# A feature-interaction kernel: Gram products in half-bank stretches, layers 2 and 3 one pair later

### Which function is being tuned?

```python
e = jnp.stack([tbl_f[ids[:, f]] for f in range(26)], axis=1)        # 2048 x 26 x 128
combined = jnp.concatenate([r_dense_features[:, None, :], e], axis=1)
interactions = jnp.einsum('bfd,bgd->bfg', combined, combined)       # 27 x 27 a sample
z = jnp.concatenate([r_dense_features, interactions[:, iu0, iu1]], axis=1)   # above the diagonal
h = jnp.concatenate([z, r_dense_features], axis=1)                  # 2048 x 607
h = jnp.maximum(h @ W_top1 + b_top1, 0.0)                           # 512
h = jnp.maximum(h @ W_top2 + b_top2, 0.0)                           # 256
y = h @ W_top3                                                      # 1
```

### What was edited?

Nothing is computed differently; instructions are reordered on three engines. On TensorE a bank of Gram products is made in two halves (`eighth`, 16 instructions each), and other work stands between the halves. In the first half of a pair these are selections 0 and 1, turns 1 and 2, both blocks of layer 2 and layer 3 of pair i-2, which stood in the second half of pair i-1 before. In the second half each of the first four turns is followed by half a bank, a block of layer 1 and half a bank. ScalarE evicts in the new order, with the first three selections behind all Gram products of the pair before. VectorE does `relu2` and `result` of pair i-2 between one-hot matrices 3, 4 and 5 of pair i. The first pair keeps its order, the last gets layer 2 into its second half.

```diff
@@ -357,26 +357,30 @@
                                        stop=(c == VC - 1 and part is low))
                 mm.then_inc(s_sel, 1)
 
-            def gram(i, a, banks):
+            def gram(i, a, banks, halves=(0, 1)):
 
                 t = 2 * i + a
-                if 0 in banks:
+                if 0 in banks and 0 in halves:
 
                     pe.wait_ge(s_feats, NQ * (t + 1))
                     pe.wait_ge(s_fsel, SEL * (i + 1))
                     pe.wait_ge(s_fdense, t + 1)
                 for b in banks:
                     n = NG * t + b
-                    if not (isinstance(n, int) and n < 2):
+                    if 0 in halves and not (isinstance(n, int) and n < 2):
 
                         pe.wait_ge(s_prods, n - 1)
-                    for k in range(GB):
+                    for k in [GB // 2 * h + k for h in halves for k in range(GB // 2)]:
                         for tile in range(COLS):
                             js = slice(EACH * tile, EACH * tile + EACH)
                             group = feats[a][:, GB * b + k, js, :].rearrange("d j f -> d (j f)")
                             mm = pe.matmul(p_gram[b % 2][WIDE * tile:WIDE * tile + BLK, BLKC * k:BLKC * k + BLKC], group,
                                            feats[a][:, GB * b + k, js, 1:C], start=True, stop=True)
-                    mm.then_inc(s_gram, 1)
+                    if 1 in halves:
+                        mm.then_inc(s_gram, 1)
+
+            def eighth(i, a, p):
+                gram(i, a, (p // 2,), (p % 2,))
 
 
 
@@ -450,44 +454,71 @@
 
             both = slice(0, PAIR)
 
-            def pair(i, first=False, second=False, last=False):
-
-                if second:
-                    gram(0, 1, range(NG))
+            def first_pair():
+
                 for q in range(NQ):
-                    if first:
-                        for k in selections(q, first, second):
-                            select(i, k, first, second)
-                    turn(i, 0, q, first)
-                    if q < 2 and not (first or second):
-                        gram(i - 1, 1, range(NH * q, NH * q + (NH + 1) // 2))
-                        if q == 0:
-                            select(i, 0)
-                        gram(i - 1, 1, range(NH * q + (NH + 1) // 2, NH * q + NH))
-                    for k in selections(q, first, second) if not first else ():
-                        select(i, k, first, second)
-
-                if second:
-                    pe.wait_ge(s_weights, 112)
-                    pe.wait_ge(s_wdense, 1)
-                    pe.wait_ge(s_dense, 32)
+                    for k in selections(q, True, False):
+                        select(0, k, first=True)
+                    turn(0, 0, q, first=True)
                 for q in range(NQ):
-                    turn(i, 1, q, first)
+                    turn(0, 1, q, first=True)
                     if q < 2:
-                        for m in range(2 * q, 2 * q + 2):
-                            if not first:
-                                layer1(i - 1, m, first=second)
-                            gram(i, 0, range(NH * m // 2, NH * (m + 1) // 2))
-                    if first and q < EARLY:
+                        gram(0, 0, range(NH * q, NH * q + NH))
                         select(1, q, second=True)
-                    if q in (2, 3) and not first:
-                        layer2(i - 1, both, (q - 2,))
-                    if q == NQ - 1 and not (first or last):
-                        layer3(i - 1, both)
+
+            def second_pair():
+
+                gram(0, 1, range(NG))
+                for q in range(NQ):
+                    turn(1, 0, q)
+                    for k in selections(q, False, True):
+                        select(1, k, second=True)
+                pe.wait_ge(s_weights, 112)
+                pe.wait_ge(s_wdense, 1)
+                pe.wait_ge(s_dense, 32)
+                second_half(1, first=True)
+
+            def second_half(i, first=False, last=False):
+
+                for q in range(NQ):
+                    if last and q == NQ - 1:
+                        layer2(i - 1, both, (0,))
+                    turn(i, 1, q)
+                    if q < M1:
+                        eighth(i, 0, 2 * q)
+                        layer1(i - 1, q, first=first)
+                        eighth(i, 0, 2 * q + 1)
+                if last:
+                    layer2(i - 1, both, (1,))
+
+            def pair(i, last=False):
+
+                turn(i, 0, 0)
+                eighth(i - 1, 1, 0)
+                select(i, 0)
+                eighth(i - 1, 1, 1)
+                layer2(i - 2, both, (0,))
+                eighth(i - 1, 1, 2)
+                select(i, 1)
+                eighth(i - 1, 1, 3)
+                layer2(i - 2, both, (1,))
+                eighth(i - 1, 1, 4)
+                turn(i, 0, 1)
+                eighth(i - 1, 1, 5)
+                layer3(i - 2, both)
+                eighth(i - 1, 1, 6)
+                turn(i, 0, 2)
+                eighth(i - 1, 1, 7)
+                select(i, 2)
+                for q in range(3, NQ):
+                    turn(i, 0, q)
+                    for k in range(3 * q - 6, 3 * q - 3):
+                        select(i, k)
+                second_half(i, last=last)
 
             pe.wait_ge(s_ident, 1)
-            pair(0, first=True)
-            pair(1, second=True)
+            first_pair()
+            second_pair()
             with pe.Fori(2, NP - 1) as i:
                 pair(i)
             pair(NP - 1, last=True)
@@ -557,41 +588,67 @@
                     nc.scalar.activation(prods[a][0:RISE, :, GB * b:GB * b + GB], src, ACT.Copy)\
                       .then_inc(s_prods, 1)
 
-            def pair(i, first=False, second=False):
-
-                if not first:
-                    act.wait_ge(s_gram, NG * (2 * i - 1))
-                keep_dense(i, 0)
-                if second:
-                    keep_prods(0, 1, range(NG), first=True)
+            def first_pair():
+
+                keep_dense(0, 0)
                 for q in range(NQ):
-                    if first:
-                        for k in selections(q, first, second):
-                            if k + 2 < SEL:
-                                high_bits(k + 2)
-                            keep_selected(i, k, first)
-                    keep(i, 0, q, first)
-                    if not (first or second) and q < 2:
-                        keep_prods(i - 1, 1, range(NH * q, NH * q + NH))
-                    if second and q == 0:
+                    for k in selections(q, True, False):
+                        if k + 2 < SEL:
+                            high_bits(k + 2)
+                        keep_selected(0, k, first=True)
+                    keep(0, 0, q, first=True)
+                keep_dense(0, 1)
+                for q in range(NQ):
+                    keep(0, 1, q, first=True)
+                    if q < 2:
+                        keep_prods(0, 0, range(NH * q, NH * q + NH), first=True)
+
+            def second_pair():
+
+                act.wait_ge(s_gram, NG)
+                keep_dense(1, 0)
+                keep_prods(0, 1, range(NG), first=True)
+                for q in range(NQ):
+                    keep(1, 0, q)
+                    if q == 0:
                         for k in range(EARLY):
-                            keep_selected(i, k)
-                    if q == 1 and not (first or second):
-                        keep_selected(i, 0)
-                    for k in selections(q, first, second) if not first else ():
-                        keep_selected(i, k, first)
+                            keep_selected(1, k)
+                    for k in selections(q, False, True):
+                        keep_selected(1, k)
+                second_half(1)
+
+            def second_half(i):
+
                 keep_dense(i, 1)
                 for q in range(NQ):
-                    keep(i, 1, q, first)
-                    if q < 2:
-                        keep_prods(i, 0, range(NH * q, NH * q + NH), first=first)
+                    keep(i, 1, q)
+                    if q < NG:
+                        keep_prods(i, 0, (q,))
+
+            def pair(i):
+
+                act.wait_ge(s_gram, NG * (2 * i - 1))
+                keep_dense(i, 0)
+                keep(i, 0, 0)
+                keep_prods(i - 1, 1, (0, 1))
+                keep(i, 0, 1)
+                keep_prods(i - 1, 1, (2,))
+                keep(i, 0, 2)
+                keep_prods(i - 1, 1, (3,))
+                for k in range(3):
+                    keep_selected(i, k)
+                for q in range(3, NQ):
+                    keep(i, 0, q)
+                    for k in range(3 * q - 6, 3 * q - 3):
+                        keep_selected(i, k)
+                second_half(i)
 
             for k in range(2):
                 high_bits(k)
             act.wait_ge(s_dense, 16)
-            pair(0, first=True)
```

(13 more changed lines are left out.)

### What did one profiled run look like?

The page is one execution under the profiler, slowest core; times in us unless marked ns, Lnnn a source line. Parts: engine busy times, 40 slices in busy tenths (PEclk is TensorE's granted clock), DMA queues, the critical chain, the costliest instruction groups (busy, mean ns, idle before and its releaser), DMA issues.

```text
span 547.1 us, 9642 instructions
## 1 busy us (share of the span) xinstructions
PE 397.0 (73%) x3968; PEld 349.1 (64%) x3968; DVE 208.2 (38%) x156; ACT 163.5 (30%) x314; POOL 257.4 (47%) x278
## 2 busy tenths in 40 slices
PE   0700686378783888857986798848986788869997
PEld 0700675378562786636975687737965677759887
DVE  5602974115131362223622372413623262338112
ACT  1200451243321233312332253212422243325330
POOL 6774455636465254642556555552556555620000
PEclk9955878668896799957999799957999799979999
DMA  8921621762143131422215141431215131312021
GB/s 232 273 56 29 190 69 34 200 139 74 36 98 97 31 75 31 100 95 45 64 36 155 34 91 38 91 103 36 69 38 153 36 88 42 65 25 54 2 49 32
DMA packets 62754, 43.87 MB, mean 80 GB/s; under 512 B 51313, under 2 KB 55240, under 8 KB 61836
## 3 DMA queue, kind: packets, MB, share of 16 engines
q1 hardware_dynamic: 52468, 25.48, 18.5%
q0 software_dynamic: 8704, 17.84, 12.3%
q10 hardware_dynamic: 1560, 0.24, 0.3%
HBM read 37.78 MB, written 5.76 MB: 80 GB/s over the span
## 4 chain that ended last, share of the span: by engine, by line
PE 58%; issue 17%; another core or an unknown queue 12%; DVE 7%; ACT 3%; DMA 2%; ACTq 0%; SPq 0%; DVEq 0%
PE p_sel L355 26%; PE p_gram L377 13%; PE p_mlp L398 6%; PE p_turn L336 5%; PE p_mlp L435 4%; PE p_mlp L392 2%; DVE onehot L643 2%; ACT feats L542 2%; DVE low L623 2%; DVE p_gram L614 2%; PE p_mlp L447 1%; DMA ids_all<-in_ids_t 1%; DMA square<-prods 1%; DVE h L653 1%
## 5 line engine op out<-in xcount | busy, mean ns | idle before, releaser
L308 POOL DMA_INDIRECT rows<-in_table,index x272 | 256.8, 944 | 225.5 <-PE p_turn L336 119.5
L643 DVE TENSOR_TENSOR onehot<-ids_all,p_rows 128x2048 fp32r<-128x2048 int32 x72 | 162.8, 2282 | 174.8 <-PE p_sel L355 107.7
L355 PE MATMUL p_sel<-onehot,high 125*128 125x256 f32 x576 | 169.0, 323 | 77.7 <-DVE low L623 44.5
L355 PEld LDWEIGHTS p_sel<-onehot,high 125*128 125x128 f32 x576 | 126.4, 219 | 87.2 <-issue 86.1
L355 PE MATMUL p_sel<-onehot,low 125*128 125x256 f32 x576 | 163.4, 313 | 12.7 <-issue 12.1
L355 PEld LDWEIGHTS p_sel<-onehot,low 125*128 125x128 f32 x576 | 127.4, 221 | 16.5 <-issue 16.4
L377 PE MATMUL p_gram<-feats 128*54 128x52 f32 x2048 | 83.3, 229 | 47.4 <-issue 43.4
L377 PEld LDWEIGHTS p_gram<-feats 128*54 128x54 f32 x2048 | 70.3, 142 | 68.0 <-issue 64.1
L521 ACT ACTIVATE feats<-p_turn 128x512 f32<-128x512 f32 (+1 forms) x80 | 79.6, 1000 | 60.7 <-remote 40.1
L557 ACT ACTIVATE prods<-p_gram 118x416 f32<-118x416 f32 x64 | 33.2, 521 | 165.1 <-remote 122.3
L542 ACT ACTIVATE feats<-p_sel 128x128 f32<-128x128 f32 x144 | 45.4, 441 | 109.6 <-PE p_sel L355 63.0
(11 more groups left out here) (29 smaller groups left out, 87.5 us busy)
## 6 DMA issues: line engine op xcount, KB each, us to landing
ids_all<-in_ids_t SPq DMA_DIRECT2D x7, 1152.0 KB
square<-prods SPq DMA_DIRECT2D x62, 87.8 KB
rows<-in_table,index POOLq DMA_INDIRECT x272
prods<-in_table SPq DMA_DIRECT2D x9, 448.0 KB
pairs<-square SPq DMA_DIRECT2D x14, 117.0 KB
dense<-in_x_t SPq DMA_DIRECT2D x1, 896.0 KB
pairs<-square SPq DMA_DIRECT2D x7, 104.0 KB
wpairs<-in_w_pairs SPq DMA_DIRECT2D x1, 702.0 KB
```

The lines of the kernel that those rows point to most:

```text
L308: pool.indirect_dma_start(out=rows[a][:, f, :], out_offset=None, in_=tables[f], in_offset=bass.IndirectOffsetOnAxis(ap=index[:, (2 * i + a ...
L355: mm = pe.matmul(p_sel[k % 2][:, 0:PAIR], part[k][0:VP, c, :], hot, start=(c == 0 and part is high), stop=(c == VC - 1 and part is low))
L643: nc.vector.tensor_tensor(onehot[k % RING][:, :, :], at, of, ALU.is_equal).then_inc(s_onehot, 1)
```

### How long did it take before?

| | before |
|---|---|
| time, median of 3 runs | 552.49 us (550.72 to 563.13) |
| time of the profiled execution | 549.27 us |
| span of the profiled execution | 547.1 us |
| mean granted TensorE clock | 0.863 |
| TensorE matmuls busy | 397.0 us (73%) |
| VectorE busy | 208.2 us (38%) |
| ScalarE busy | 163.5 us (30%) |
| GpSimd busy | 257.4 us (47%) |
| chain that ended last | PE 58%, issue 17%, unknown queue 12%, DVE 7%, ACT 3% |
| one matmul of layer 2 (x112) | 384 ns |
| one matmul of a selection (x1152) | 313 to 323 ns |
| one Gram matmul (x2048) | 229 ns |
| one one-hot matrix on VectorE (x72) | 2282 ns |

### Faster or slower?

Slower: a run takes 4.2% more time than it did.

| | before | changed |
|---|---|---|
| time, median of 10 runs each | 551.59 us | 576.32 us |
| time of the profiled execution | 549.27 us | 575.33 us |
| span of the profiled execution | 547.1 us | 573.1 us |
| mean granted TensorE clock | 0.863 | 0.842 |
| TensorE matmuls busy | 397.0 us | 410.1 us |

The changed kernel is slower: ratio 1.042, 95% interval 1.038 to 1.046, about 25 us. All work is the same (3968 matmuls and 3968 weight loads in both), and VectorE, ScalarE and GpSimd are busy for the same time within 3 us.

The account below looks back on a forecast made before the run. TensorE was taken to bound the loop; stalls given back and VectorE waits saved, less the bare wait before selection 2, net 2.7 us a pair, some 13 us over about 5 pairs: 552.5 to 539.5, predicted 540 us (524 to 556, 8 in 10).

Parts of the forecast that it names:

- TensorE bounds the loop: In the loop: TensorE is the limit, busy 73% of the span, most of its idle time there without releaser.
- its stalls without releaser are short instructions that outrun the fetching: Pair start and second half: short instructions use up what is fetched; 28.8 us lost before Gram, 23.6 before selections, in 300 us.
- The changed order gives back stalls: Longer matmuls among short ones: 1.5 to 2 us a pair back in the second half, 2 us at the loop's start.
- Layers 2 and 3 stop waiting for VectorE: Layers 2 and 3, moved to the loop's start, no longer wait for VectorE: some 0.7 us gained.
- The wait before selection 2: about 2 us, 1.5 us a pair lost with the lower clock: Between last Gram half and selection 2: ScalarE's evictions stand bare, about 2 us; 1.5 us a pair lost with lower clock.
- The way to the other side: Issue stalls only move; bare wait before selection 2 plus half clock costs 2.5 us in six pairs: 567 us; chance 0.12.

### Why was the prediction wrong?

The forecast was 540 us, 2% faster; the changed kernel took 576.32 us against 551.59, a ratio of 1.042.

**The main cause.** The new order makes TensorE wait longer for ScalarE in every pair, and this costs more than the stalls that it saves. (A stall is idle time of TensorE for which the profile shows no cause; a stretch is a run of matmuls of one kind; Gram is made in half banks of 16 instructions in the new order.) In the loop a pair takes 65.7 us instead of 61.7. TensorE's waits for other engines grew from 3.3 to 11.5 us a pair: 6.0 us before selection 2 and 4.7 us at the start of a pair are nearly all of it. Its stalls fell from 9.7 to 4.0 us (idle time before selection 2 is counted as a wait in both, also where the profile names no cause for it), and it was busy for 50.3 us instead of 48.7, at a granted clock of 0.85 instead of 0.88. Together this is 4.0 us a pair, in six pairs 24 of the 25 us that were lost. The wait at the start of a pair is shown by taking it out: with layers 2 and 3 alone put back where they stood, its 4.7 us went and the ratio to the kernel before fell from 1.042 to 1.011. The wait before selection 2 was not won back in any run with the gathers in; what it costs there is read from the trace alone.

The new order costs time without the gathers, too. With the indirect gathers left out of both kernels the kernel before took 408.3 us and the changed one 442.7 us: 34.4 us, in six pairs of 47.8 instead of 42.0 us. Two things make up these 5.8 us a pair, the halving of the Gram banks and the place of selection 1 between the halves, and their shares depend on which is taken out first. With selection 1 alone put behind the last half bank 3.5 us a pair go; with whole banks and selection 1 left in its new place 4.9 us go (the kernel took 410.2 us). The loss is in their meeting:

- With half banks, the place of selection 1 costs 3.5 us. Nothing is left to do between the last half bank of a pair and selection 2, whose PSUM bank ScalarE empties only after it has evicted that half bank. TensorE, without gathers, changed order:

```profile
191.80 0.61 PE L375 MATMUL p_gram<-feats 128*54 128x52 f32 x16
194.02 0.55 PE L353 MATMUL p_sel<-onehot,high 125*128 125x256 f32 x1 [1.60 <-ACT feats L571]
```

and the granted clock around it (the stretch, then its length, busy us and instructions of the five engines, then granted clock, DMA share, GB/s):

```profile
190.00:194.00 4.00, 2.41 (x43) 2.06 (x43) 0.00 (x0) 2.82 (x8) 0.00 (x0) 1.00 0.00 0
194.00:197.40 3.40, 3.38 (x16) 3.40 (x16) 0.00 (x0) 0.34 (x2) 0.00 (x0) 0.50 0.50 80
197.40:200.00 2.60, 2.60 (x24) 2.60 (x24) 2.29 (x2) 1.65 (x3) 0.00 (x0) 1.00 0.24 34
```

Ahead of it TensorE did layer 3, two half banks and a turn, 1.05 us or less each, and then nothing for 1.6 us; from 194.0 the clock is at its lower level, 1.2 GHz, for 3.4 us: selection 2 takes 3.5 us instead of 2.0. With selection 1 alone put behind the last half bank, still without gathers, both went and the kernel took 421.4 us, 21.3 us less. With whole banks the wait is 1.2 us, and the clock stayed at its upper level behind it in all passes but one; so the same place of selection 1 costs little there, at most the 0.9 us a pair by which that kernel is behind the one before.

- What is left then, 2.3 us (44.3 against 42.0 us a pair), is mostly the halving. It makes 15 or 16 stretches of Gram a pair out of 7 (12 with layers 2 and 3 back). Without gathers a stretch of 64 Gram instructions takes 1.74 us to the next matmul, one of 32 takes 0.93 us, one of 16 takes 0.54 us. The timeline of TensorE in the order of before, without gathers:

```profile
180.14 1.01 PE L375 MATMUL p_gram<-feats 128*54 128x52 f32 x32
181.07 0.66 PE L334 MATMUL p_turn<-ident,rows 128*128 128x128 f32 x4
181.66 1.81 PE L375 MATMUL p_gram<-feats 128*54 128x52 f32 x64
```

Sixteen more instructions add 0.39 us, 32 more add 0.81 us, so 0.12 to 0.15 us are for the stretch and not for its matmuls; turns and layers at its edges take up to 0.1 us longer too. The halving with layers 2 and 3 and selection 1 where they stood, without gathers, took 423.1 us, 14.9 us more than the order of before. The Trainium skill, page "TensorEngine Tiling (Array Packing)", section "Key Properties", says that changing the tiling mode drains TensorE. By that rule each stretch of these Gram matmuls, which use the array as two column tiles of 64, pays at its edges; the trace agrees in so far as there is such a price, 0.12 to 0.15 us and up to 0.1 us beside it. It does not show that the tiling is the reason: the first matmul of a selection takes 0.22 us to the next behind Gram, but also 0.19 us behind a turn, which is not made in column tiles, against 0.12 us inside the selection.

With the gathers in the loss is 25 us and not 34.4, but it is made up otherwise, of longer waits and fewer stalls, and the parts behave otherwise: selection 1 put back alone gave 1.033, not told apart from 1.042, selection 1 and both layers put back 1.054, whole banks 1.057. Only the layers put back without selection 1 brought the time near that of before.

Point by point:

- *TensorE bounds the loop, and its stalls without releaser are short instructions that outrun the fetching.* The first half is right: with the gathers left out of the kernel before, TensorE was idle for 0.7 us of a pair's 42.0. The second is wrong. With the same instructions and the same loop, and only GpSimd's gathers left out, every such stall went in both kernels, and 143 us of the 552 with them. Nor is anything fetched from memory while the stalls happen. From 270 to 440 us these are stalls of TensorE in the kernel before, and then all queues that moved packets; the two queues that carry instructions moved none:

```profile
PE p_gram L377 <- issue: 21.3, 27, 1.9
PE p_sel L355 <- issue: 9.2, 14, 1.5
q1 hardware_dynamic: 15432, 6.06, 14.0%
q0 software_dynamic: 3082, 6.30, 14.0%
```

  The Trainium skill, page "Runtime: NRT & Kernel Launch", section "Instruction fetch mechanics", speaks of a fetch stall at a taken branch whose target is not in the window. The branch at the end of each pass is still there without the gathers, and no stall stands behind it; so no run here shows such a stall.
- *The changed order gives back stalls: 1.5 to 2 us in the second half, 2 us at the start.* The direction was right and the size too small. In 300 us the stalls of Gram fell from 28.8 to 15.3 us; those of selections were 23.6 us in 32 pieces and became five, nearly all of it the new wait. A pair's stalls went from 9.7 to 4.0 us.
- *Layers 2 and 3 stop waiting for VectorE: 0.7 us a pair.* Right: the 0.2 and 0.5 us ahead of them are gone.
- *The wait before selection 2: about 2 us, 1.5 us a pair lost with the lower clock.* This term was mis-sized: the wait was 6.0 us, three times what was forecast. The kernel before waited 1.8 us a pair there, so about 4 us came in, and with the clock behind it more. I had added up ScalarE's own work (an eviction of a bank, two of a selection) and taken for granted that it starts when the last half bank ends. It started 4.8 us later, as the semaphore update of TensorE is recorded 4.8 us after the modelled end of the half bank. Even without late updates, with the gathers left out, the wait with the clock behind it cost 3.5 us.
- *Nothing was said of the start of a pair.* That is the step that was missing; the sum has no term for it, and it cost 4.7 us a pair. In the kernel before, both blocks of layer 2 and layer 3 stood between the last bank of tile 0 and the next pair's first bank; the change moved them away, and the first half bank of the next pair met ScalarE 4.7 us early, in every pair. With the layers put back there, and all else changed, that wait was gone and the kernel took 563.1 us beside 561.5 us for the kernel before, a ratio of 1.011 (0.999 to 1.023).
- *Nothing was said of what a stretch of Gram costs by itself.* The halving with the rest put back, without gathers, cost 2.6 us a pair, 1.8 us of it in longer stretches of work.
- *The way to the other side: the stalls only move, and the wait before selection 2 costs 2.5 us a pair, 567 us.* The wait was the right one, and too small; that nothing would be gained on the stalls did not hold. It had a chance of 0.12.

Not settled: why the gathers stall TensorE. In the changed kernel a third of its semaphore updates came over 0.9 us after the modelled end (78 of 239), without gathers none of 219. Whether GpSimd's issuing does it or the traffic of the gathers was not parted. Nor is it settled where a given stall falls: with gathers, whole banks in the changed order took 587.3 us, a ratio of 1.057, though without gathers this order is within 2 us of the best (410.2 against 408.3). Selection 1 put behind the last half bank took the wait before selection 2 from 6.0 to 4.1 us a pair and the one at the start of a pair down too, and stalls ahead of Gram and turns took most of it. And layers 2 and 3 put back were worth 3% with selection 1 between the half banks, and nothing with it behind them (1.054 against 1.033, with intervals that overlap). The kernels without gathers ran once each, and layers back with selection 1 in its new place was not run without gathers. Those orders differ in how their work meets the stalls, and the trace shows the result, not the rule.

### What carries over to other kernels?

Ask of each piece of work that is moved what wait it covers where it stands now: here selection 1 covered ScalarE's evictions before selection 2, and layers 2 and 3 covered them at the start of a pair. Take the parts of a change out one by one and in more than one order: here the part taken out first looked like the larger one. Size such a wait by when the consumer starts in the trace and not by the sum of its instructions, as an update can arrive microseconds after the matmul ends. And before a row of stalls that the profile gives no cause for is put down to a cause, take the suspected cause out in one run: a kernel with its gathers left out, run in both orders, also shows what the reordering itself costs.

### What did the runs show of the hardware?

- 238 indirect gathers less took 143 us off the kernel before (551.6 to 408.3 us) and 134 us off the changed one, though no wait of TensorE in either trace names their data. While they ran, TensorE's semaphore updates came up to 10.6 us late in the kernel before and up to 5.3 us late in the changed one for banks of Gram products; without them at most 0.03 us.
- A stretch of Gram matmuls on two column tiles costs 0.12 to 0.15 us beside its matmuls.
- While the gathers ran, TensorE stalled with nothing to fetch: from 270 to 440 us of the kernel before it lost 21.3 us ahead of Gram matmuls and 9.2 us ahead of selections, and no instruction packet moved.
- The clock made an idle stretch of 1.6 us cost about twice as much: the selection behind it ran at 1.2 GHz and took 3.5 us instead of 2.0. An idle stretch of 1.2 us, behind whole banks, left the clock up in all passes but one.
